# Attention and experts on one core: a reordered first load, an earlier half of one vector step, a second buffer for down columns

## The diff under test

VectorE does group 0 of the context at the head of unit 27, ahead of the first half of the row maxima, and group 1 where both stood. At the start the loads go in another order and x one sequence at a time; the biases are folded after the first projection; the -1 rows of three key stacks are copied by DMA instead of set by GpSimd; two of the six copies of the first sequence's keys are issued by ScalarE. The shared expert's weights are loaded in pieces during the units. The down columns of a block's second half have two places, the second of them in `swd`, and are copied one block ahead; the last output is scaled in two halves by two engines.

```diff
-        wd_half = X[:, 6:8, :]
+        wd_half = X[:, 6:8, :], swd
 ...
         @block.sync
         def _(sp):
+            def load_x(n):
+                sp.dma_start(X[:, n, :], x[n]).then_inc(x_in[n % 4], 16)
+
+            load_x(0)
+            sp.dma_start(cf[:], const_f).then_inc(consts_in, 16)
             sp.dma_start(wsm, w_small).then_inc(weights_in, 16)
-            sp.dma_start(X[:, 0, :], x[0]).then_inc(x_in[0], 16)
-            sp.dma_start(cf[:], const_f).then_inc(consts_in, 16)
-            sp.dma_start(cb_f, const_b).then_inc(consts_in, 16)
-            sp.dma_start(X[:, 1:4, :], x[1:4].rearrange("n p t -> p n t")).then_inc(x_in[1], 16)
-            sp.dma_start(X[:, 4:, :], x[4:].rearrange("n p t -> p n t")).then_inc(x_in[2], 16)
-            sp.dma_start(swgu[:], sw_gu).then_inc(shared_in, 16)
-            sp.dma_start(swd[:], sw_d).then_inc(shared_in, 16)
+            load_x(1)
+            sp.dma_start(cb_f, const_b).then_inc(bands_in, 16)
+            load_x(2)
+            load_x(3)
 ...
                 if (n := at(U, -6)) is not None:
                     send_k(n, (2, 5))
-                    sp.wait_ge(k_p2, n + 1)
-                    send_k(n, (1,))
+                    if n > 0:
+                        sp.wait_ge(k_p2, n + 1)
+                        send_k(n, (1,))
                 if (n := at(U, -5)) is not None:
-                    send_k(n, (4,))
+                    if n > 0:
+                        send_k(n, (4,))
                     sp.wait_ge(k_p3, n + 1)
                     send_k(n, (3,))
+                if (n := at(U, -33)) is not None and n >= 4:
+                    load_x(n)
+                for c in range(4):
+                    if U == UNITS * (2 + c) + 6:
+                        sp.dma_start(swgu[:, c, :], sw_gu[:, c, :]).then_inc(shared_in, 16)
 ...
         @block.gpsimd
-                for b, unit in enumerate((-6, 2, 8, 9)):
-                    if U == unit:
-                        ones_rows(b)
+            v.memset(kstack[0][STACK:STACK + 3, :, :], -1.0).then_inc(ones_set, 1)
+            pool.wait_ge(ones_set, 1)
+            pool.wait_ge(consts_in, 16)
 ...
         @block.tensor
-            for g in range(2):
-                last = mm(misc[0][:, 0:1], wsm[:, W_O + P * g:W_O + P * g + P], wsm[:, BV0 + g:BV0 + g + 1],
-                          start=(g == 0), stop=(g == 1))
 ...
-            pe.wait_ge(beff_ready, 1)
 ...
                 if (n := at(U, -9)) is not None:
                     project_k(n)
+                    if n == 0:
+                        fold_biases()
 ...
-                    last = mm(yb[k.buf][GROUP:P, :], actT[:, k.buf, c, GROUP:P], wd_half[:, c, :],
+                    last = mm(yb[k.buf][GROUP:P, :], actT[:, k.buf, c, GROUP:P], wd_half[k.buf][:, c, :],
 ...
         @block.scalar
                 if (n := at(U, -7)) is not None:
                     second_k(n)
+                    if n == 0:
+                        act.wait_ge(k_p2, 1)
+                        for g in (1, 4):
+                            act.dma_start(kstack[0][g:STACK:STACK // D, :, :],
+                                          kparts[:, K_PARTS[g], :]).then_inc(k_in[0], 16)
+                        biases_out()
+                if U == 1:
+                    copy_ones()
 ...
-                if (n := at(U, -21)) is not None:
+                n = 1 if U == SECOND_NORM else at(U, -21)
+                if n is not None and (n != 1 or U == SECOND_NORM):
                     normalise1(n)
 ...
             def step_routed(k):
 ...
-                wd_copy(k)
+                if k.n + 1 < SEQS + BLOCKS:
+                    wd_copy(k.plus(1))
 ...
-                    act.wait_ge(dn_mm, k.n)
+                    act.wait_ge(dn_mm, k.n - 1)
                 stand(act, SCALAR, wd_in, need)
-                nc.scalar.copy(wd_half.rearrange("p a n -> p (a n)"),
+                nc.scalar.copy(wd_half[k.buf].rearrange("p a n -> p (a n)"),
 ...
+            wd_copy(Turn(SEQS, 0, 2))
             for k in range(BLOCKS):
                 step_routed(Turn(SEQS + k, 0, 2))
-            result(Turn(SEQS + BLOCKS - 1, 0, 2))
+            result(Turn(SEQS + BLOCKS - 1, 0, 2), 0)
 ...
         @block.vector
-            def normalise_out(n):
+            def normalise_out(n, g):
                 after(dve, proj_mm, n)
-                for g in range(2):
-                    dve.wait_ge(den_mm, 2 * n + g + 1)
-                    v.tensor_tensor(onorm[g], ounorm[g], misc[g][:], ALU.mult).then_inc(o_ready, 1)
+                dve.wait_ge(den_mm, 2 * n + g + 1)
+                v.tensor_tensor(onorm[g], ounorm[g], misc[g][:], ALU.mult).then_inc(o_ready, 1)
 ...
                     max_rows(n)
+                if (n := at(U, 27)) is not None:
+                    normalise_out(n, 0)
                 if p := piece(U, -1):
                     maximum(*p, 0)
 ...
                 if (n := at(U, 27)) is not None:
-                    normalise_out(n)
+                    normalise_out(n, 1)
 ...
+            v.tensor_scalar(y_out[GROUP:P, last % 2, :], yb[last % 2][GROUP:P, :],
+                            gate_of[GROUP:P, BLOCKS - 1:BLOCKS], None, ALU.mult).then_inc(last_half, 1)
```

More of the change, by code:

```diff
@@ L52 @@
 DRAIN, DRAINED = UNITS * (SEQS - 1) + 20, 6
+SECOND_NORM = -10
 MASKED = -1e38
@@ L183, in xattn_moe_kernel @@
         ones_f = sb("ones_f", [EXPERTS, P])
+        warm = sb("warm", [EXPERTS, 1])
         bias_diag = sb("bias_diag", [EXPERTS, EXPERTS])
@@ L223, in xattn_moe_kernel @@
         s1, s2, oacc, misc = bank[0:2], bank[2:4], bank[4:6], bank[6:8]
-        consts_in, weights_in, shared_in = sem("consts_in"), sem("weights_in"), sem("shared_in")
-        x_in = [sem(f"x_in{i}") for i in range(3)]
+        consts_in, bands_in, weights_in, shared_in = (
+            sem(s) for s in ("consts_in", "bands_in", "weights_in", "shared_in"))
+        x_in = [sem(f"x_in{i}") for i in range(4)]
         enc_in = [sem(f"enc_in{i}") for i in range(2)]
@@ L242, in xattn_moe_kernel @@
         setup = sem("setup")
-        ones_set = sem("ones_set")
+        ones_set, ones_in = sem("ones_set"), sem("ones_in")
         beff_mm, beff_ready = sem("beff_mm"), sem("beff_ready")
@@ L268, in xattn_moe_kernel @@
         route, shifted, exp_done = sem("route"), sem("shifted"), sem("exp_done")
-        half_ready = sem("half_ready")
+        half_ready, last_half = sem("half_ready"), sem("last_half")
         member_ready, rank_mm, hot_blocks, hot_ready, table_mm, tables_ready = (
@@ L355, in step @@
                     send_k(n, (2, 5))
-                    sp.wait_ge(k_p2, n + 1)
-                    send_k(n, (1,))
+                    if n > 0:
+                        sp.wait_ge(k_p2, n + 1)
+                        send_k(n, (1,))
                 if (n := at(U, -5)) is not None:
-                    send_k(n, (4,))
+                    if n > 0:
+                        send_k(n, (4,))
                     sp.wait_ge(k_p3, n + 1)
                     send_k(n, (3,))
+                if (n := at(U, -33)) is not None and n >= 4:
[3 more added lines that the diff above has]
+                        sp.dma_start(swgu[:, c, :], sw_gu[:, c, :]).then_inc(shared_in, 16)
+                for c in range(2):
+                    if U == UNITS * (6 + c) + 6:
+                        sp.dma_start(swd[:, c, :], sw_d[:, c, :]).then_inc(shared_in, 16)
                 for k, unit in enumerate((25, 27, 30, 33)):
@@ L394, in _ @@
         def _(pool):
-            pool.wait_ge(consts_in, 32)
             v = nc.gpsimd
@@ L452, in gate @@
                 v.tensor_tensor(gated, gated, enc[n % 2], ALU.mult).then_inc(gated_ready, 1)
[L454 to L459, removed]
             def step(U):
@@ L504, in add_group @@
                 else:
+                    if j == BLOCKS - 1:
+                        pool.wait_ge(last_half, 1)
                     if j > 0:
@@ L534, in _, with fold_biases @@
             pe.wait_ge(weights_in, 16)
-            for g in range(2):
-                last = mm(misc[0][:, 0:1], wsm[:, W_O + P * g:W_O + P * g + P], wsm[:, BV0 + g:BV0 + g + 1],
-                          start=(g == 0), stop=(g == 1))
[L539 to L543, removed]
-            pe.wait_ge(beff_ready, 1)
+            pe.wait_ge(consts_in, 16)
+            def fold_biases():
+                for g in range(2):
+                    last = mm(oacc[0][:, 0:1], wsm[:, W_O + P * g:W_O + P * g + P], wsm[:, BV0 + g:BV0 + g + 1],
+                              start=(g == 0), stop=(g == 1))
+                last.then_inc(beff_mm, 1)
+                pe.wait_ge(setup, 4)
+                pe.wait_ge(diag_ready, 1)
+                mm(oacc[1][:, 0:EXPERTS], ones_f[:], bias_diag[:], start=True, stop=True).then_inc(bias_mm, 1)
             def scores(n, j, half):
@@ L565, in shifted_scores @@
                 if j == 0 and half == 0:
-                    if n < RING:
-                        pe.wait_ge(ones_set, n + 1)
```

(67 more changed lines are left out.)

## What the kernel has to compute

```python
x = x + xattn(layernorm(x), ctx)      # both over the last axis
x = x + ffn(layernorm(x))

def xattn(mask, encodings):           # mask: 16 x 128 x 512
    q, k, v = split(transpose(mask) @ w_in.T + b_in)
    scores = q @ k.T / sqrt(16)       # per head
    attn = softmax(where(abs(i - j) <= 64, scores, min))
    o = transpose((attn @ v) @ w_out.T + b_out)
    return w_ct.T @ (relu(o) * encodings) + b_ct

def ffn(xt):                          # xt: tokens x 512
    probs = softmax(xt @ Wr.T + bias)
    w, idx = top_k(probs, 2); w = w / (w.sum() + 1e-9)
    y_e = (silu(xt @ Wg[e]) * (xt @ Wu[e])) @ Wd[e]
    return sum of w * y_e over the two + (silu(xt @ sWg) * (xt @ sWu)) @ sWd
```

## Where the time went without the edit

| what | value |
|---|---|
| time, median of 3 | 740.88 us (739.94 to 742.74) |
| the profiled execution, its own time | 737.99 us |
| its span in the trace | 735.7 us |
| TensorE matmuls busy | 662.5 us, 90% of the span |
| VectorE, ScalarE, GpSimd busy | 393.0, 365.9, 441.9 us |
| TensorE busy, 0 to 30 us | 7.49 us |
| TensorE busy, 112 to 307 us | 184.64 us of 195 |
| TensorE busy, 474 to 718 us (routed blocks) | 243.01 us of 244 |

### One profiled run, no edit

One profiled execution on the slowest core, in us unless ns is written; L12 is line 12 of the kernel. 1 busy time (PEld: TensorE's weight loads), 2 busy tenths in 40 slices (PEclk: granted clock), 3 DMA queues, 4 the chain that ended last, 5 costly groups with the idle time before them and its releaser, 6 DMA issues.

```text
span 735.7 us, 13972 instructions
## 1 busy us (share of the span) xinstructions
PE 662.5 (90%) x4134; PEld 325.5 (44%) x4134; DVE 393.0 (53%) x1423; ACT 365.9 (50%) x688; POOL 441.9 (60%) x656
## 2 busy tenths in 40 slices
PE   3369889999999999998999999999999999999992
PEld 1135446555555555554444545433333333333330
DVE  3388787888889888873122679322222222222220
ACT  2227666677767776656622322144444444444441
POOL 1568777788888777866610000235766677757663
PEclk9979999999999999998999999999999999999996
DMA  9824423344443334411388872624666665545520
GB/s 322 225 75 110 110 78 91 113 118 119 119 115 111 106 99 116 119 33 43 93 292 339 321 279 72 201 47 99 116 141 134 138 140 117 112 97 86 87 41 1
DMA packets 64474, 95.18 MB, mean 129 GB/s; under 512 B 18065, under 2 KB 42769, under 8 KB 62225
## 3 DMA queue, kind: packets, MB, share of 16 engines
q1 hardware_dynamic: 50048, 66.75, 29.3%
q0 software_dynamic: 9600, 18.89, 14.2%
q10 hardware_dynamic: 4752, 8.65, 3.3%
HBM read 50.99 MB, written 19.14 MB: 95 GB/s over the span
## 4 chain that ended last, share of the span: by engine, by line
PE 78%; DVE 6%; POOL 5%; issue 4%; DMA 3%; ACT 2%; SPq 2%; ACTq 0%; POOLq 0%; DVEq 0%
PE bank L757 19%; PE bank L788 9%; PE bank L556 6%; PE bank L586 6%; PE bank L572 5%; PE bank L744 4%; PE bank L776 4%; PE bank L636 3%; PE bank L737 3%; PE bank L768 2%; PE bank L598 2%; PE bank L613 2%; PE bank L722 2%; DVE bank L1135 2%; PE bank L607 2%
## 5 line engine op out<-in xcount | busy, mean ns | idle before, releaser
L1135 DVE CUSTOM_DVE_ANT_0 bank<-bank,cb 128x192 f32<-128x192 f32 (+1 forms) x512 | 186.6, 416 | 42.4 <-PE bank L556 40.3
L919 ACT ACTIVATE wgu<-bank 128x384 f32<-128x384 f32 (+1 forms) x256 | 125.9, 550 | 46.7 <-PE bank L572 46.2
L757 PE MATMUL bank<-wgu,rowsT 128*64 x320 | 145.9, 599 | 0.0
L759 PE MATMUL bank<-X,rowsT 128*64 128x512 f32 x320 | 145.9, 598 | 0.0
L1367 DVE TENSOR_TENSOR act_in<-act_in,bank 128x256 f32<-128x256 f32 x56 | 23.6, 421 | 197.4 <-ACT act_in L1023 160.9
L556 PE MATMUL bank<-wgu 96*128 96x192 bf16 (+1 forms) x512 | 95.7, 272 | 21.2 <-DMA wgu<-wgu 10.7
L443 POOL TENSOR_SCALAR_AFFINE_SELECT wgu<-wgu 128x512 f32<-128x512 f32 (+1 forms) x128 | 74.5, 582 | 52.6 <-ACT wgu L919 52.4
L493 POOL DMA_INDIRECT rows<-xn_rows,gather_i x40 | 43.2, 1080 | 88.7 <-DVE gate_of L1362 61.8
L509 POOL DMA_INDIRECT out<-y_out,scatter x40 | 62.5, 1561 | 38.1 <-DMA out<-y_out,scatter_i 22.6
L509 POOL DMA_INDIRECT out<-y_out,scatter_i x40 | 66.4, 1660 | 31.3 <-issue 21.5
L556 PEld LDWEIGHTS bank<-wgu 96*128 96x128 bf16 x512 | 46.4, 102 | 80.1 <-issue 50.9
(11 more groups left out here) (169 smaller groups left out, 1048.9 us busy)
## 6 DMA issues: line engine op xcount, KB each, us to landing
wgu<-wgu SPq DMA_DIRECT2D x192, 128.0 KB, 2.5
wgu<-w_gu SPq DMA_DIRECT2D x16, 1024.0 KB, 13.8
X<-w_d SPq DMA_DIRECT2D x16, 512.0 KB
out<-y_out ACTq DMA_DIRECT2D x17, 256.0 KB, 3.8
wgu<-ctx SPq DMA_DIRECT2D x16, 256.0 KB, 3.3
xn_rows<-xn SPq DMA_DIRECT2D x16, 256.0 KB, 2.4
rows<-xn_rows ACTq DMA_DIRECT2D x16, 256.0 KB, 3.2
X<-x SPq DMA_DIRECT2D x1, 3072.0 KB, 16.1
```

The lines of the kernel that those rows point to most:

```text
L757: mm(gb[k.buf][0:GROUP, :], rowsT[:, k.buf, c, 0:GROUP], wgu[:, bass.ds(e * 2048 + 512 * c, 512)], start=(c == 0), stop=(c == 3))
L759: last = mm(gb[k.buf][GROUP:P, :], rowsT[:, k.buf, c, GROUP:P], gu_half[:, k.buf, 512 * c:512 * c + 512], start=(c == 0), stop=(c == 3))
L919: nc.scalar.activation(probs[j % 4][:, 2 * half:2 * half + 2, 0:w], s2[half][:].rearrange("p (j c) -> p j c", j=2)[:, :, 0:w], ACT.Exp, sc ...
L1135: last = v.tensor_tensor_reduce(o, o, cb[:, B_MASK + off:B_MASK + off + w], 1.0, MASKED * 2.0, ALU.add, ALU.max, rowmaxes[n % 2][:, h + i, ...
```

## A guess before measuring

Changes can give time only where TensorE stands still. Opening 9, units 5 and routed blocks 2.5 us were summed to about 17 us less, so 723.5 us from 740.88; range 716 to 730.

## Measured

New time over old: 0.9699, so faster.

| what | before | after |
|---|---|---|
| median | 741.81 us (739.94 to 745.96, 4 runs) | 720.23 us (718.41 to 721.22, 4 runs) |
| ratio | 1 | 0.9699, 95% interval 0.9652 to 0.9746 |
| the profiled execution, its own time | 737.99 us | 721.22 us |
| its span | 735.7 us | 719.0 us |

A forecast was written before the change was run, and what follows sets the result against it.

The forecast's parts named there:

- The opening: Start of the kernel: first projection at about 8 us, first scores at about 20.5, some 9 us earlier.
- The units behind them keep their pace: Units after the first scores: they keep their pace behind a start some 9 us earlier.
- The rival: Filling, from a follow-up: GpSimd no longer sets -1 rows, value projections 15 us earlier from the fifth on, 726.5 us.
- Group 0 first: Units: the bank is freed about 0.75 us earlier, taking 0.45 us of each of 11 query projection waits: 5 us.
- The last block: Routed blocks: down columns copied a block ahead mostly remove the last block's 2.5 us wait; 2.5 us saved.
- scaling the last output in two halves: End of the routed blocks: gives nothing, since both scatters wait in line behind it.
- The way to the other side: Row maxima delay TensorE about 1 us in each of 16 sequences, opening gives nothing: 755 us; chance of slower 0.03.

## Looking back

### Why the prediction was right, and where its steps were wrong

The forecast was 723.5 us, 716 to 730; the measured 720.23 us lies in it. The forecast's terms, 9, 5 and 2.5 us, add to 16.5 us, which from 740.88 gives 724.4; the 723.5 stated is 0.9 less. The saving came out larger than forecast, 21.6 us by the medians. The main cause of the outcome is the opening: with the new opening alone the kernel takes 10.5 us less (728.47 against 738.96), and the kernel after takes 9.8 us more (730.01 against 720.23) when the bulk loads, the last twelve sequences of x and the shared expert's weights, 4.5 MB in all, are put back into the opening (the two were timed apart, and the kernel before differed by 2.9 us between these times). Group 0 of the context first, alone, gives 8.0 us, the two places for down columns, alone, 3.5 us. The three sum to 22.0 us. Their intervals are wide (8.9 to 16.3, 5.6 to 14.8 and 0.7 to 5.5 us), so that they hardly touch each other is likely and not shown. Three things that the forecast did not have partly cancel in the profiled executions, which is luck: 2.8 us won in the filling of the pipeline by the clock, 3.2 us lost to the clock at the end of the attention, and 2.1 us lost in one routed block.

- **The opening was put at 9 us; the trace shows 10.8.** The forecast followed one chain: first projection at 8 us, first copy at 11.6, last issue done at 18, last landing at 20.5. The trace has 6.90, 9.70, 16.56 and 18.95, so the chain is right, and its first two links came earlier than forecast. What the forecast had too small is the bulk loads, which it counted only in the last landing, at 3.8 us (6.3 less 2.5). With the new opening and the bulk loads left in, the first scores came at 29.06 in place of 19.08: the last copy was issued 4.2 us later and took 5.8 us longer to land. Read as separate worths, the links don't add. The bulk loads taken out alone brought the first scores forward by 4.1 us (29.90 to 25.82); everything else of the new opening with the bulk loads left in brought 0.8 us (29.06), within what an unchanged opening differs between traces (29.87 to 30.76); both together 10.8 (19.08). The copies were held twice, by a chain of twelve issues behind the projection and by some 4.5 MB that the 16 DMA engines had to move first, and both limits ended within a few microseconds of each other. Either alone frees only the difference to the other. A forecast that had been asked for one half alone would have been wrong by that reasoning. The two issues moved to ScalarE were worth 0.7 us of it, in one execution.
- **"The units behind them keep their pace" was wrong, to the good.** Between the first scores and the sixth sequence's values the kernel after gained another 4.4 us. Before, two stretches of the filling ran at granted clock 0.92, and in each the projection of queries that had just waited 1.0 us took 2.04 us where others take 1.10. From the fourth to the sixth sequence's values the kernel before took 43.0 us, the kernel with the new opening alone, which has the waits but no dip, 40.3, and the kernel after 39.0: 2.8 us of the gain are the clock, and 1.3 are group 0 first. With group 0 first there is no such wait, and in all four traces that have it these stretches stand at 1.00; of the four traces without it, three have a dip there (0.92 twice in one, 0.85 in each of the other two) and one has none. That the wait brings the dip on is therefore possible and not shown; the 2.8 us may be a matter of which execution was profiled. The rival, that GpSimd's time for the -1 rows was freed, is out: the new opening alone was 12.0 us ahead at this point, only 1.4 more than at its first scores, and its clock there was 1.00 too.
- **Group 0 first at 0.45 us of each of 11 waits, 5 us: right in mechanism and near in size.** The forecast took the bank to be free 0.75 us earlier; the wait of 1.0 us is gone altogether, 0.2 us in all is left, so the bank came free at least 1.0 us earlier. The beat of a sequence in a full pipeline fell from 19.62 to 19.10 us, 0.52 each, 4.8 us over nine beats. It is half of the 1.0 us wait, for the reason given: VectorE does the same work in the unit, and TensorE then waits for the row maxima. That wait grew from 10.3 us in 20 to 14.5 us in 32, against 11.5 us removed. With the 1.3 us of the filling the term comes to 6.1 us. Alone the step measured 8.0 us (5.6 to 14.8 by its interval); in its trace the stretches of the filling stand at clock 1.00, and by the trace before such dips cost 2.8 us, but the term by itself lies within the interval too.
- **The last block at 2.5 us: met, but about half of it is the clock.** From the last transposes to the last scatter 9.44 us became 6.79 us, 2.65 less: the 2.5 us wait for the copied down columns became 0.83, and the matmuls behind it ran at 0.43 us a pair, not about 0.83. But in two other kernels with one place (the new opening alone, group 0 first alone) the pairs ran at 0.43 behind the same 2.5 us wait, and this piece took 8.18 and 8.16 us. So the second place is worth 1.4 us where the clock holds, and 2.65 to 3.1 where it falls in the pause, which it did in two kernels of four. Alone it measured 3.5 us (0.7 to 5.5). What ends this piece now are four scatters one after the other, 1.70 us apart (705.17 to 710.28): the last output is ready at 707.49, 1.1 us before its first scatter starts at 708.58. That bears out the forecast that scaling the last output in two halves gives nothing: the halves, on two engines at the same moment, take 0.68 and 0.76 us, the whole output before took 0.69. No run tried it by itself.
- **Not foreseen: two losses in the profiled execution.** At the end of the attention, from the 15th sequence's reciprocals to the 16th's, TensorE took 19.6 us at clock 0.83 where 16.4 us had sufficed; it isn't part of the change, since all seven other traces have 16.4 us there, also that of the same kernel with the keys' copies on one queue. And one routed block took 8.2 us in place of 6.1, behind a scatter that landed 5.7 us after its start. This block is late in all four traces that have the new opening, and in none of the four without it; why the opening should reach so far was not tried. With one place for the down columns, in the kernel with the new opening alone, the same block took 11.0 us; in the three kernels with two places it took 8.0 to 8.2. So the second place probably hides some 2.8 us of it. That the spans differ by 16.7 us and the medians by 21.6 lies in which executions were profiled: that of before took 3.8 us less than its median, that of after 1.0 us more.
- **The way to the other side**, TensorE waiting 1 us more for the row maxima in each sequence and x's single loads holding up the copies, came to 4.2 us of waits in all, paid for by the 11.5 us removed; the loads held up nothing, the copies landed in 2.4 us.

### What to carry to other kernels

Before pricing an earlier start, list every limit that ends near the first useful work: the chain of issues and the bytes ahead of it on the DMA engines. Take both away together, or expect only the difference; here 4.1 and 0.8 us alone, 10.8 together. When a pipeline's producer frees a bank that another engine waits for, let it do that half first, and expect about half the wait, here 0.52 of 1.0 us: the producer's own later work moves back, and the waits for it grew.

### What the runs showed of the hardware that was not expected

- Copies of 128 KB inside the chip's memory landed in a median of 2.4 us with little else under way, and 12.7 to 13.6 us after their issue behind some 4.5 MB of loads. Two copies from another issuing engine, behind no load of their own queue, moved from 19.16 to 23.58 us with issues at 15.17 and 15.91; without the loads they moved from 16.18 to 17.42 with issues at 14.77 and 15.52.
- Waits of TensorE of 1.0 us in an almost full pipeline were followed by half the clock in the filling in three kernels of four (matmul pairs of 2.04 us instead of 1.10), while the same waits later in the same kernels were not followed by it.
- A pause of 2.5 us in the last block was followed by matmul pairs of about 0.83 us in two kernels and of 0.43 in two others with the same pause; behind a pause of 0.8 us all four kernels that have it stayed at 0.43.
